# A two-layer graph network: ScalarE also fetches sender rows in layer 0, and SP fetches fifteen rows a pair in place of twelve in layer 1

## What was changed

One entry is added to the list and one is altered; no other line differs. In layer 0 ScalarE fetches eight rows a pair for one chunk in 32 halves (chunk 2 of the half) from half 16 on. In layer 1 SP fetches fifteen rows a pair in place of twelve, for one chunk in 18 halves in place of one in 22. GpSimd leaves out the chunks so served. Both entries use `by_rows` buffers that exist already.

```diff
     row_halves = [Rows(0, "sp", 3, 16, 22, 12, halves),
-                  Rows(1, "sp", 3, 16, 22, 12, halves),
+                  Rows(0, "act", 2, 16, 32, 8, halves),
+                  Rows(1, "sp", 3, 16, 18, 15, halves),
                   Rows(1, "act", 2, 16, 20, 13, halves)]
```

## The program it belongs to

```python
# layer 0
h = features @ W_lin.T
basis = gaussian_smearing(edge_distances)             # 50 per edge
ef = shifted_softplus(basis @ Wf1 + bf1) @ Wf2 + bf2
messages = h[senders] * ef
agg = segment_sum(messages, receivers, num_segments=N_NODES)
out0 = shifted_softplus(agg @ Wm1 + bm1) @ Wm2 + bm2
# layer 1
xs, xv = up-projections of s and v                    # together 128 floats a node
h = silu(silu(emb @ mlp_w0 + mlp_b0) @ mlp_w1 + mlp_b1)
w = (h @ mlp_w2 + mlp_b2).reshape(-1, 4, MUL)
ss = xs[senders]; vv = xv[senders]
m0, m1, m2, m3 = products of w, ss, vv and the edge's direction
msg_s, msg_v = segment sums over receivers, then the output products
# the whole
x = layernorm(x + layer0(x)); x = layernorm(x + layer1(x))
```

## The kernel as it stood

| what | value |
|---|---|
| median of 3 executions | 2025.52 us |
| lowest, highest | 2024.88, 2029.13 us |
| the profiled execution, its own time | 2020.94 us |
| its span in the profile | 2018.9 us |
| granted TensorE clock, mean | 0.874 |
| busy share PE, DVE, ACT, POOL | 82%, 70%, 32%, 73% |

### Profiler output for the unedited kernel

One profiled execution on the slowest core, in us unless ns is written; L12 is line 12 of the kernel. 1 busy time (PEld: TensorE's weight loads), 2 busy tenths in 40 slices (PEclk: granted clock), 3 DMA queues, 4 the chain that ended last, 5 costly groups with the idle time before them and its releaser, 6 DMA issues.

```text
span 2018.9 us, 39761 instructions
## 1 busy us (share of the span) xinstructions
PE 1646.4 (82%) x10130; PEld 1225.8 (61%) x10130; DVE 1406.5 (70%) x3184; ACT 642.7 (32%) x975; POOL 1475.4 (73%) x1587
## 2 busy tenths in 40 slices
PE   4877787877788788888779878888888888998886
PEld 4665565665566666655546656666666666666565
DVE  5785655657566667666658777787777777777876
ACT  3554444444444444444341111121121122121211
POOL 5777777777777777777737777777777777777774
PEclk8788878889788878888969899899999999889988
DMA  7322223222222322222412222222222222222232
GB/s 198 105 81 81 82 81 87 81 81 81 81 81 82 84 82 81 82 81 82 117 38 58 58 60 59 59 58 58 59 59 59 59 59 58 58 60 59 59 108 44
DMA packets 105034, 151.32 MB, mean 75 GB/s; under 512 B 36700, under 2 KB 65030, under 8 KB 104702
## 3 DMA queue, kind: packets, MB, share of 16 engines
q0 software_dynamic: 49888, 101.54, 18.8%
q1 hardware_dynamic: 52528, 44.62, 7.3%
q10 hardware_dynamic: 2384, 2.54, 0.4%
HBM read 135.33 MB, written 13.21 MB: 74 GB/s over the span
## 4 chain that ended last, share of the span: by engine, by line
POOL 67%; issue 23%; PE 5%; DVE 3%; DMA 2%; ACT 1%; SPq 0%; DVEq 0%; ACTq 0%
POOL sent L554 67%; PE bank L964 1%; DMA sent<-up_table,senders 1%; PE bank L979 1%; DMA x_sb<-in_x 0%; PE bank L1069 0%; PE bank L1016 0%; DMA radial_embedding<-basis 0%; PE bank L1041 0%; PE bank L1035 0%; PE bank L966 0%; DMA sent<-h_table,senders 0%; DVE msg L1373 0%; PE bank L926 0%; DMA basis<-near_lengths 0%
## 5 line engine op out<-in xcount | busy, mean ns | idle before, releaser
L554 POOL DMA_INDIRECT sent<-h_table,senders x776 | 732.8, 944 | 256.8 <-issue 234.8
L554 POOL DMA_INDIRECT sent<-up_table,senders x768 | 724.7, 944 | 263.1 <-issue 231.9
L979 PE MATMUL bank<-onehot,msg 128*128 128x128 f32 x4704 | 717.6, 309 | 115.3 <-DVE msg L1408 107.1
L979 PEld LDWEIGHTS bank<-onehot,msg 128*128 128x128 f32 x4704 | 639.3, 216 | 283.2 <-DVE msg L1408 180.3
L964 PE MATMUL bank<-Wf_sb,hid 128*128 128x128 f32 x1568 | 258.3, 316 | 174.9 <-DVE msg L1373 173.4
L964 PEld LDWEIGHTS bank<-Wf_sb,hid 128*128 128x128 f32 x1568 | 227.0, 223 | 199.5 <-DVE msg L1373 196.7
L1373 DVE TENSOR_TENSOR msg<-bank,sent 128x512 f32<-128x512 f32 x196 | 135.4, 691 | 289.8 <-issue 245.9
L1324 DVE TENSOR_TENSOR onehot<-relT,bank 128x512 f32<-128x512 f32 x392 | 265.6, 677 | 11.0 <-PE bank L979 10.6
L1389 DVE TENSOR_TENSOR dots<-sent,bank 128x384 f32<-128x384 f32 x196 | 108.6, 554 | 214.3 <-DMA sent<-up_table,senders 212.0
L785 ACT ACTIVATE soft<-soft 128x512 f32<-128x512 f32 x196 | 122.7, 626 | 383.6 <-DVE soft L1344 383.6
L872 ACT ACTIVATE h<-bank,cols 128x512 f32<-128x512 f32 x98 | 67.3, 687 | 379.7 <-PE bank L1041 248.5
(11 more groups left out here) (145 smaller groups left out, 1431.0 us busy)
## 6 DMA issues: line engine op xcount, KB each, us to landing
basis<-in_edge_weight SPq DMA_DIRECT2D x196, 100.0 KB
by_rows_sp<-h_table SPq DMA_DIRECT2D x1024, 0.5 KB
by_rows_sp<-up_table SPq DMA_DIRECT2D x1024, 0.5 KB
by_rows_act<-up_table ACTq DMA_DIRECT2D x1024, 0.5 KB
sent<-h_table,senders POOLq DMA_INDIRECT x776
sent<-up_table,senders POOLq DMA_INDIRECT x768
basis<-near_lengths SPq DMA_DIRECT2D x196, 16.0 KB
radial_embedding<-basis SPq DMA_DIRECT2D x196, 16.0 KB
```

The source lines that it names most:

```text
L554: pool.indirect_dma_start(sent[:, n % SLOTS, j, :], None, table, bass.IndirectOffsetOnAxis(pick, 0))\
L979: last = t_.matmul(ps[:, k, :], msg[:, p, j, k * P:(k + 1) * P], onehot[:, p, j, :], start=(j == 0), stop=(j == HALF_CHUNKS - 1))
```

## Forecast, written ahead of the run

GpSimd's gathers were taken to set the pace in both edge layers, with added work beside that path. Six gathers fewer at 1.246 us give 7.5 us less: 2018.2 us forecast, range 2015.0 to 2023.5.

## Measured

The kernel needs nearly the same time, 0.4% less.

The median fell from 2025.61 us (six executions, 2024.88 to 2029.13) to 2018.56 us (six, 2017.77 to 2020.33): 7.05 us less, ratio 0.996 with a 95% interval of 0.995 to 0.997. The forecast was 2018.2 us.

The account below looks back on a forecast made before the run.

Parts of the forecast that it names:

- its sum: GpSimd in both layers: six gathers fewer, five in layer 0 and one in layer 1, 6 x 1.246 = 7.5 us saved.
- six gathers fewer: GpSimd's gathers: 776 become 771 in layer 0 and 768 become 767 in layer 1, each costing busy time plus issue.
- ScalarE's fetches are free: ScalarE, layer 0: 640 row fetches, 169 us, about 1.06 us a half, fit in its 383.6 us wait for VectorE's clamp.
- The feared case: Layer 0: ScalarE's fetches delay the softplus, GpSimd loses 0.1 us in each of 180 halves, 18 us, about 2036; slower, chance 0.05.
- SP's price in layer 1: SP, layer 1: fifteen fetches at 0.264 us take about 4.0 us of a pair of nearly 10 us, beside GpSimd's path.
- GpSimd's pace to hold: Layer 1 already runs two row streams at layer 0's price per gather, so about 1.246 us a gather should stay.
- the sixth gather: Layer 1: SP's altered entry serves nine chunks in place of eight, one gather fewer, priced at 1.246 us.

## Afterwards

### Why the time came out as forecast, and which step failed

**What made the kernel faster: GpSimd issues five gathers fewer in layer 0.** The median fell by 7.05 us, to 2018.56 us, where 2018.2 us had been forecast (its sum, 7.5 us off 2025.5, gives 2018.0): six gathers fewer, five in layer 0 and one in layer 1, at 1.25 us each. GpSimd's gathers start 1.25 us apart through both layers with hardly a wait (1518 idle spells of at most 0.3 us each), so it sets the pace, and each gather left out moves all that follows 1.25 us forward. The trace of the kernel with ScalarE's fetches in layer 0 alone shows this as steps of 1.25 us after each of the five served halves, 6.2 us by half 192. That kernel had a ratio of 0.9953 (0.994 to 0.9965) to the one before; the full change, 0.996 (0.995 to 0.997), 7.05 us by the medians. Five chunks left out with nothing fetched in their place gave 0.9966 (0.9952 to 0.998). The five gathers account for 6.2 us of the forecast's 7.5.

**ScalarE's fetches are free, as forecast, though they take more than forecast.** The prediction priced 640 fetches at 235 + 29 ns, 169 us. Each also has a register operation of 37 ns, and each group of four a load of sender numbers of 0.49 us, 160 of them: 640 x 0.301 + 160 x 0.49 = 271 us. ScalarE had this time: its idle time ahead of the exponentials alone was 383.6 us; it fell to 212.3 us, and that ahead of the basis, which holds fetches too, grew from 66.2 to 142.7 us. With the fetches made and nothing left out, the ratio was 1.0002 (0.9993 to 1.0011), so their price is at most 2.2 us. The feared case, messages late beyond the ring of four halves, did not come: GpSimd's waits for messages were 4.2 us in layer 0 with the change and 3.6 us before.

Number and length of the loads of sender numbers, from their line between 110 and 960 us of the changed kernel (min/median/max ns; one of ScalarE's 160 starts before this stretch):

```profile
L455 SPq TENSOR_LOAD <-src_i x174: 449/1327/1555, 109.4 to 958.2; - x174
L455 ACTq TENSOR_LOAD <-src_i x159: 482/491/540, 113.4 to 887.2; - x159
```

**The step that failed is SP's price in layer 1.** The prediction took 4.0 us for SP's fifteen rows a pair, the transfers alone, expected GpSimd's pace to hold, and counted the sixth gather at 1.25 us. From the first row to the last the fetches of a pair took 8.3 to 8.5 us in the timeline, and with the first load ahead of them and the `emb_in` transfer a pair of fifteen rows took 10.6 us on the mean. Every ninth pair holds eight rows and took 5.6 us, so SP's mean pair was 10.1 us, against 9.8 us for GpSimd's (633 gathers at 1.2508 us in 81 pairs). So SP fell behind by about 22 us over 162 halves (813 against 792 us), its queue without a single wait in that stretch, `emb_in` came late for TensorE (28.5 us of waits, and 29.6 us with SP's fifteen rows alone, but none before, none with the layer 0 entry alone and none with loads of eight), and GpSimd lost 1.6 us in one stall late in the layer. Ahead of that stall TensorE had waited 2.9 us for `emb_in`, after which its granted clock was 0.50 for about 6 us. With SP's fifteen rows alone, layer 1 took 959.5 us from first to last gather, and 959.6 and 959.7 us in two kernels of the same pace with one gather more: the saving there was 0.1 to 0.2 us. With the full change and the sender numbers loaded eight at a time, which cut SP's fetching to 789 us, the stall was gone and layer 1 took 1.4 us less than before. The failed step cost the forecast about 1 us of 7.5. That the total still came out within 0.4 us is in part luck: the interval of the ratio, 0.995 to 0.997, is 6 to 10 us and can't tell 7.5 us from the 6.2 us that layer 0 gives alone. A forecast of the layer 1 part by itself would have been wrong.

**What blurs the size.** The profiled executions of this study fall into two groups by the mean distance of GpSimd's starts: 1.2485 to 1.2487 us (before, ScalarE's entry alone, 29 left out, loads of eight) and 1.2508 to 1.2513 us (the full change and the other three), in both layers alike. The change is not what picks it: fetches and fifteen rows stand on both sides, and GpSimd's one affine select, at the start of the program and ahead of all gathers, took 282 to 283 ns in the first four executions and 285 ns in the other four. It is GpSimd's own: ScalarE's softplus logarithm took 721.5 to 721.6 ns on the mean in all eight. Over 1538 gathers the 0.0023 us are 3.5 us. With it the two profiled spans add up: 6 x 1.25 = 7.5 us saved; 3.5 us lost to the pace, 1.6 us to the stall, and 2.2 us by the differences at the start, between the layers and after the last gather (0.3 and 0.9, 0.2, 0.8 us), leave 0.2 us, where the spans differ by 0.4. What sets the pace of an execution stays open, and so does whether the timed executions of both kernels hold it in equal parts. This may also be why the entry in layer 0 alone measured 9.5 us less, more than its five gathers are worth; no run shows it.

**Who issues, and when a gather has landed.** The Trainium skill, page "DMA: Bandwidth & Descriptors", section "Issuing engines are not separate DMA queues", says that transfers issued by ScalarE, SP or GpSimd run on the same 16 DMA engines, and that issuing from several only saves the issuing sequencer's time. The trace is in line with it: the 16 engines' DMA share did not fall when ScalarE took over five chunks (0.29 before, 0.31 after, between 500 and 700 us), and what was won was GpSimd's issue time alone. The Trainium skill, page "Perfetto Trace Analysis", section "DMA Instruction — SWDGE (GPSIMD)", says that such an instruction's end in the profile is the end of making descriptors, not of moving data. The trace agrees: in the changed kernel the last gather ended 0.94 us after its start at 1994.71 us, and VectorE was released by its landing only at 1998.96 us:

```profile
1994.71 0.94 POOL L555 DMA_INDIRECT sent<-up_table,senders  x1 [0.30 <-issue]
...
1998.96 0.55 DVE L1390 TENSOR_TENSOR dots<-sent,bank 128x384 f32<-128x384 f32 x1 [3.13 <-DMA sent<-up_table,senders]
```

### What to carry to other kernels

Where one engine issues one instruction after another with nothing but its fixed gap between them, count its instructions: each one taken away is worth the distance of two starts, as long as the next limit is not reached. Price the queue that takes the work over by the distance of two whole rounds in its own timeline, with register loads and everything else it issues, and hold that against the round of the pacing engine; here it was 10.1 us against 9.8 on the mean, 10.6 us in the pairs with fifteen rows, and the sum by transfer times had said 4.0. A queue that falls behind costs nothing until its lead is gone, so look for a stall late in a stage, or for a stretch in which the queue no longer waits at all, as here between 1082 and 1894 us.

### What the runs showed of the hardware that was not expected

The gather's pace has two values, 1.2486 and 1.2511 us, that hold through a whole profiled execution: 3.5 us of 2018, half the effect measured here. GpSimd's other instructions show it from the start of the program, and ScalarE's don't.

A load of sender numbers into registers is long, and its length hangs on where it starts as well as on its count. With each load's count and place taken from the program's order, seven numbers on SP in layer 1 of the changed kernel took a median of 1.17 us where the first one's place among the sender numbers is a multiple of four (45 loads), and 1.74 us elsewhere (108 loads). In the kernel with loads of eight, eight took 0.74 us from a multiple of four (27 loads) and 1.92 us elsewhere (54 loads): less than seven in the one case, more in the other. Four from such a place took 0.49 us on ScalarE and one number 0.54 us on SP. So a load of seven costs as much as five to eight of SP's row transfers (0.228 us each), and loads of four or eight that start at multiples of four are the cheap ones; a kernel that fetches with such loads alone in layer 1 was not run.

And the limit behind GpSimd is near: with 29 chunks left out of layer 0 only 28.7 of 36 us were gained, since SP's rows and basis transfers take 9.8 us a pair there on the mean and GpSimd's gathers only 9.5.
